# Six split tiles per piece instead of five in a graph layer with routed experts, and the work that moves with it

### What is the reference?

```python
h = item_feat @ W_item.T + b_item                 # 10000 x 128
b = layernorm(x) @ W_user.T + b_user              # 10000 x 128
x = x + relu(adj @ h + b)                         # adj 10000 x 10000, f32
t = layernorm(x)                                  # second norm
probs = softmax(t @ Wr + br)                      # 8 experts, the best 2 are taken
xn = layernorm(t)                                 # third norm
y  = gelu((xn * ln_g[e] + ln_b[e]) @ W1[e] + b1[e]) @ W2[e] + b2[e]
out = x + t_weighted_sum_of_the_two_experts(y)
```

### What was edited?

Six tiles of each piece are split instead of five, and TensorE adds seven whole tiles. ScalarE makes the high copies in two parts of three tiles. GpSimd makes the rests of the first five; VectorE makes the sixth, between the two halves of the next piece. The rows of the third norm, which VectorE wrote with eight operations per chunk, are written by ScalarE with four scaled copies and one plain copy, from a shift that VectorE computes; the last chunk keeps the old form. To make room, `xn2` uses the buffer of `xn1`, `xnT` that of `gT`, and `rem_T` and `rem_nat` share one tensor; `xnT` is written one piece later, and `early_table` moved one piece later and to another buffer.

```diff
-    SPLIT = 5
+    SPLIT = 6
+    PART = SPLIT // 2
...
-        rem_nat = sb("rem_nat", [BLK, R, BLK])
-        rem_T = sb("rem_T", [BLK, U])
+        rem = sb("rem", [2 * BLK, U])
+        rem_T = rem[0:BLK, :]
+        rem_nat = rem[BLK:2 * BLK, :].rearrange("p (r j) -> p r j", j=BLK)
...
-        xnT = sb("xnT", [P, U])
         gT = sb("gT", [P, U])
+        xnT = gT
         x1 = sb("x1", [P, U // P, D])
-        xn2 = sb("xn2", [P, U // P, D])
+        xn2 = xn1
...
+            def expert_rows(k1):
+                act.wait_ge(shift3_ready, k1.c + 1)
+                after(act, scattered[k1.s], k1.before * (4 * K * 16))
+                for t, t0, m in k1.tiles():
+                    ins = act.activation(rows[:, k1.s, t, 0, 0:D], xn2[:, t, :], ACT.Identity,
+                                         bias=shift3[:, t:t + 1], scale=rstds[2][:, t:t + 1])
+                ins.then_inc(rows_first, 1)
+                act.wait_ge(rows_first, k1.c + 1)
+                act.activation(rows[:, k1.s, :, 1, 0:D], rows[:, k1.s, :, 0, 0:D], ACT.Copy).then_inc(rows_made, 1)
...
-                        act.activation(adj_high[:, :, 0:k.n], adjT[:, i % TS, WHOLE:KP, 0:k.n], ACT.Copy
-                                       ).then_inc(adj_high_ready, 1)
+                        for a in range(0, SPLIT, PART):
+                            act.activation(adj_high[:, a:a + PART, 0:k.n], adjT[:, i % TS, WHOLE + a:WHOLE + a + PART, 0:k.n],
+                                           ACT.Copy).then_inc(adj_high_ready, 1)
...
-                    if i == 1 and k.there:
+                    if i == 2 and k.there:
 
                         act.wait_ge(xn1_turned, k.c + 1)
                         after(act, acc_done, k.c)
+                        after(act, g_turned, k.c)
                         act.activation(xnT[:, 0:k.n], ps_x[:, 0:k.n], ACT.Copy).then_inc(xnT_ready, 1)
+                    if i == 5 and k1.there:
+                        expert_rows(k1)
...
-                pool.wait_ge(adj_high_ready, k.c * PIECES + (i + 1))
-                for j in range(SPLIT):
+                for j in range(SPLIT - 1):
+                    if j % PART == 0:
+                        pool.wait_ge(adj_high_ready, k.c * (2 * PIECES) + (2 * i + j // PART + 1))
...
-                            pe.wait_ge(adj_rest_ready, k.c * (PIECES * SPLIT) + (i * SPLIT + j + 1))
+                            if j < SPLIT - 1:
+                                pe.wait_ge(adj_rest_ready, k.c * (PIECES * (SPLIT - 1)) + (i * (SPLIT - 1) + j + 1))
+                            else:
+                                pe.wait_ge(last_rest_ready, k.c * PIECES + (i + 1))
...
+            def last_rest(k, i):
+                dve.wait_ge(adj_high_ready, k.c * (2 * PIECES) + (2 * i + 2))
+                dve.tensor_tensor(adj_rest[:, i % TS, KP - 1, 0:k.n], adjT[:, i % TS, KP - 1, 0:k.n],
+                                  adj_high[:, SPLIT - 1, 0:k.n].bitcast(F32), ALU.subtract).then_inc(last_rest_ready, 1)
...
+                            if a == 0:
+                                last_rest(*((k, i - 1) if i else (k1, PIECES - 1)))
...
                     if i == 1 and k.there:
                         after(dve, xn1_turned, k.c)
+                        after(dve, xn2_turned, k.c - 1)
+                        after(dve, rows_made, k.c - 1)
                         normalise(0, xn1, xin[:, k.s, :, :], k, xn1_ready)
...
             def second_norm(k1):
                 after(dve, xn2_turned, k1.c)
+                dve.wait_ge(xn1_turned, CH if k1.last else k1.c + 2)
...
-                for t, t0, m in k.tiles():
+                if not k.last:
+                    after(dve, rows_made, k.c)
+                    dve.scalar_tensor_tensor(out=shift3[:], in0=mean_var[2][:, :, 0], scalar=-1.0, in1=rstds[2][:],
+                                             op0=ALU.mult, op1=ALU.mult).then_inc(shift3_ready, 1)
+                for t, t0, m in k.tiles() if k.last else []:
                     for n in range(K):
                         dve.tensor_scalar(rows[0:m, k.s, t, n, 0:D], xn2[0:m, t, :], mean_var[2][0:m, t, 0:1],
                                           rstds[2][0:m, t:t + 1], ALU.subtract, ALU.mult)
```

More of the change, by code:

```diff
@@ L116, in graph_moe_kernel @@
         adj_rest = placed("adj_rest", [P, TS, KP, U], adjT_at)
-        rem_nat = sb("rem_nat", [BLK, R, BLK])
-        rem_T = sb("rem_T", [BLK, U])
+        rem = sb("rem", [2 * BLK, U])
+        rem_T = rem[0:BLK, :]
+        rem_nat = rem[BLK:2 * BLK, :].rearrange("p (r j) -> p r j", j=BLK)
         xin = sb("xin", [P, 2, U // P, D])
         xn1 = sb("xn1", [P, U // P, D])
-        xnT = sb("xnT", [P, U])
         gT = sb("gT", [P, U])
+        xnT = gT
         x1 = sb("x1", [P, U // P, D])
-        xn2 = sb("xn2", [P, U // P, D])
+        xn2 = xn1
+        shift3 = sb("shift3", [P, 4])
         rows = sb("rows", [P, 2, U // P, K, ROW])
@@ L211, in graph_moe_kernel @@
         fill = spare[:, 3600:3600 + 4 * ROW].rearrange("p (t r) -> p t r", r=ROW)
-        over_early = gT[0:1, 0:E * CH].rearrange("p (e n) -> p e n", e=E)
-        past_early = gT[0:1, 192:192 + EARLY * E].rearrange("p (n e) -> p n e", e=E)
-        past_n_early = gT[0:1, 352:352 + EARLY * E].rearrange("p (n e) -> p n e", e=E)
+        over_early = xn2T[0:1, 0:E * CH].rearrange("p (e n) -> p e n", e=E)
+        past_early = xn2T[0:1, 192:192 + EARLY * E].rearrange("p (n e) -> p n e", e=E)
+        past_n_early = xn2T[0:1, 352:352 + EARLY * E].rearrange("p (n e) -> p n e", e=E)
         w_rest = placed("w_rest", [P, H], w_raw_at)
@@ L263, in graph_moe_kernel @@
         adj_rest_ready = sem("adj_rest_ready")
+        last_rest_ready = sem("last_rest_ready")
+        shift3_ready = sem("shift3_ready")
+        rows_first = sem("rows_first")
+        rows_made = sem("rows_made")
         rem_turned = sem("rem_turned")
@@ L782, in rstd @@
                 pool.wait_ge(ln_ve[n], k.c + 1)
+                if n == 2:
+                    after(pool, rows_made, k.c)
                 pool.tensor_tensor(rstds[n][:, 0:T], var_eps[n][:, 0:T], half_neg[:, 0:T], ALU.pow).then_inc(ln_rs[n], 1)
@@ L809, in dest_there @@
                 wait_alone(pool, w_rows_ready, k.c + 1)
+                if not k.last:
+                    wait_alone(pool, rows_made, k.c + 1)
                 wait_alone(pool, dest_ready, k.c + 1)
@@ L964, in step @@
                             pe.wait_ge(h_rest_ready, i + 1)
-                        pe.wait_ge(adj_high_ready, k.c * PIECES + (i + 1))
                         for j in range(SPLIT):
                             at = i * KP + WHOLE + j
+                            if j % PART == 0:
+                                pe.wait_ge(adj_high_ready, k.c * (2 * PIECES) + (2 * i + j // PART + 1))
                             pe.matmul(acc[k.s][:, 0:k.n], h_high[:, i, j, :], adj_high[:, j, 0:k.n],
@@ L1145, in step @@
                         columns()
-                    if i == 3 and k.fixed and k.c == LAST - 1:
-                        early_table()
                     if i == 1 and k3.there:
@@ L1153, in step @@
                         route_top(k2)
+                    if i == 4 and k.fixed and k.c == LAST - 1:
+                        early_table()
                     if i == 5:
@@ L1177, in second_norm @@
                 after(dve, xn2_turned, k1.c)
+                dve.wait_ge(xn1_turned, CH if k1.last else k1.c + 2)
+                if k1.last:
+                    dve.wait_ge(rows_made, k1.c)
                 normalise(1, xn2, x1, k1, xn2_ready)
@@ L1342, in _ @@
             chunks(dve, step, 6, 0)
+            last_rest(K19, PIECES - 1)
             def rows_full(k):
```

### What does the profiler show before the change?

One profiled execution on the slowest core, in us unless ns is written; L12 is line 12 of the kernel. 1 busy time (PEld: TensorE's weight loads), 2 busy tenths in 40 slices (PEclk: granted clock), 3 DMA queues, 4 the chain that ended last, 5 costly groups with the idle time before them and its releaser, 6 DMA issues.

```text
span 1762.0 us, 23491 instructions
## 1 busy us (share of the span) xinstructions
PE 1661.2 (94%) x6214; PEld 1043.2 (59%) x6214; DVE 1471.8 (84%) x2214; ACT 610.2 (35%) x556; POOL 1263.3 (72%) x1131
## 2 busy tenths in 40 slices
PE   5899999999999999999999999999999988999980
PEld 5555555555555555555555555555557766777760
DVE  2878898999999999999999999999988765777755
ACT  2322222222222222222222222222212766888860
POOL 0576668778678678678678678678677687788780
PEclk9999999999999999999999999999999999999995
DMA  9999999999999999999999999999976689777758
GB/s 239 292 335 320 319 330 313 353 335 326 350 331 332 347 341 338 334 337 340 333 337 343 332 338 339 333 335 337 338 239 186 199 266 274 243 237 237 239 166 354
DMA packets 367387, 538.14 MB, mean 305 GB/s; under 512 B 38664, under 2 KB 342368, under 8 KB 366560
## 3 DMA queue, kind: packets, MB, share of 16 engines
q1 hardware_dynamic: 221408, 301.85, 57.2%
q10 hardware_dynamic: 134848, 212.83, 36.8%
q0 software_dynamic: 11072, 22.76, 3.6%
HBM read 493.51 MB, written 43.83 MB: 305 GB/s over the span
## 4 chain that ended last, share of the span: by engine, by line
PE 72%; POOL 11%; issue 6%; DMA 5%; DVE 4%; ACT 1%; SPq 1%; POOLq 0%; DVEq 0%; ACTq 0%
PE bank L956 43%; POOL y_slots L857 8%; PE bank L973 7%; PE bank L968 7%; PE bank L970 7%; DMA y_far<-y_slots 2%; POOL adj_rest L794 1%; PE bank L996 1%; PE bank L434 1%; DMA nat<-in_adj 1%; PE bank L989 1%; DMA y_slots<-spare,place_now 1%; POOL expert_regions L803 1%; DVE adjT L1125 1%; PE bank L918 1%
## 5 line engine op out<-in xcount | busy, mean ns | idle before, releaser
L1125 DVE STREAM_TRANSPOSE adjT<-nat 128x3328 f32<-128x3328 f32 x238 | 835.3, 3547 | 100.1 <-PE bank L973 96.3
L794 POOL TENSOR_TENSOR adj_rest<-adjT,adj_high 128x512 fp32r<-128x512 f32 (+1 forms) x600 | 732.6, 1254 | 235.3 <-ACT adj_high L684 235.3
L956 PE MATMUL bank<-adjT,h_rows 128*128 128x512 f32 (+1 forms) x1920 | 831.1, 586 | 6.0 <-DVE h_rows L1096 4.1
L956 PEld LDWEIGHTS bank<-adjT,h_rows 128*128 128x128 f32 x1920 | 359.0, 190 | 419.3 <-issue 406.4
L684 ACT ACTIVATE adj_high<-adjT 128x2560 fp32r<-128x2560 f32 (+1 forms) x120 | 274.9, 2291 | 789.7 <-PE bank L973 776.8
L857 POOL DMA_INDIRECT y_slots<-spare,place_now x188 | 244.3, 1299 | 66.0 <-issue 56.9
L968 PE MATMUL bank<-adj_high,h_high 128*128 128x512 f32 (+1 forms) x600 | 278.5, 464 | 0.0
L973 PE MATMUL bank<-adj_rest,h_high 128*128 128x512 f32 (+1 forms) x600 | 233.8, 390 | 3.3 <-POOL adj_rest L794 2.0
L970 PE MATMUL bank<-adj_high,h_rest 128*128 128x512 f32 (+1 forms) x600 | 231.4, 386 | 0.0
L803 POOL DMA_INDIRECT expert_regions<-rows,dest x158 | 161.0, 1019 | 42.2 <-issue 39.0
L1047 PE MATMUL bank<-x_hi,w1s 128*128 128x512 f32 x376 | 141.6, 418 | 11.1 <-DVE x_lo L1357 11.1
(11 more groups left out here) (163 smaller groups left out, 1384.1 us busy)
## 6 DMA issues: line engine op xcount, KB each, us to landing
nat<-in_adj ACTq DMA_DIRECT2D x468, 416.0 KB, 8.6
nat<-in_adj SPq DMA_DIRECT2D x468, 416.0 KB, 8.2
w1s<-split_weights SPq DMA_DIRECT2D x47, 516.0 KB
w2s<-split_weights SPq DMA_DIRECT2D x47, 516.0 KB, 3.9
xs<-expert_regions SPq DMA_DIRECT2D x47, 260.0 KB, 4.1
y_near<-y_slots SPq DMA_DIRECT2D x3, 1792.0 KB, 10.3
xin<-in_x SPq DMA_DIRECT2D x19, 256.0 KB, 10.3
x_kept<-x SPq DMA_DIRECT2D x19, 256.0 KB, 9.1
```

The source lines that it names most:

```text
L794: pool.tensor_tensor(adj_rest[:, i % TS, WHOLE + j, 0:k.n], adjT[:, i % TS, WHOLE + j, 0:k.n], adj_high[:, j, 0:k.n].bitcast(F32), ALU.sub ...
L956: pe.matmul(acc[k.s][:, 0:k.n], h_rows[:, i * KP + j, :], adjT[:, i % TS, j, 0:k.n], start=(i == 0 and j == 0), stop=False)
L1125: dve.transpose(adjT[:, i % TS, :, a * BLK:b * BLK].rearrange("p k (r a) -> p r k a", a=BLK), nat[:, s, 0:b - a, :].rearrange("p r (k j) - ...
```

### How fast was the old version?

| what | value |
|---|---|
| time, median of three runs | 1767.79 us (1765.02 to 1791.56) |
| profiled execution, its own time | 1763.78 us |
| span of the profile | 1762.0 us |
| TensorE busy (PE) | 1661.2 us, 94% |
| VectorE busy (DVE) | 1471.8 us, 84% |
| GpSimd busy (POOL) | 1263.3 us, 72% |
| ScalarE busy (ACT) | 610.2 us, 35% |
| stretch 800 to 920 us: PE, DVE, ACT, POOL busy | 120.00, 109.58, 25.97, 94.40 us |
| same stretch: granted clock of TensorE | 1.00 of full speed |
| high copy of five tiles, ScalarE, line 684 | x120, mean 2.29 us |
| rest of one tile, GpSimd, line 794 | x600, mean 1.25 us |
| subtraction of 2048 columns in the experts' stage, VectorE, line 1421 | x47, mean 2.29 us |

### What did the forecast say?

The prediction took TensorE to bound the changed stage, with VectorE's added work mostly hidden in slack. It summed 1768 - 23 + 12 = 1757 us, and with small misses at chunk ends forecast 1760 us, range 1745 to 1790.

### Did it help?

Run time went up by 2.2%.

The changed kernel took 1806.32 us (median of four runs, 1801.59 to 1808.48) beside 1766.4 us for the kernel before: a ratio of 1.0221, 95% interval 1.0189 to 1.0253. It is slower, by about 39 us. Some executions of every kernel here are disturbed and take longer; the ratios leave these out and the medians include them, so the ratio is the number to go by.

What follows compares the result with a forecast made beforehand.

Steps and rivals of the forecast that it cites:

- TensorE's saving: One tile in each of 120 pieces, split instead of whole: 0.88 to 0.69 us, saving 0.19 us a piece, 23 us in all.
- The rest's own cost: VectorE's sixth rest, 512 columns: 0.57 us from the table, estimated 0.6 to 1.0 us beside GpSimd, 3.6 to 6.0 a chunk.
- the prediction's opposite case: Rest costs VectorE 1.3 us beside GpSimd, overruns slack by some 3 us: about 1805 us; slower by over 2% given 0.10.
- overrun its slack: VectorE's 3.8 us a chunk of waiting on TensorE was to shrink to about zero to two, mostly hiding the added work.
- The first norm in piece 0: Normalisation ends 0.43 us before TensorE turns its result; TensorE should stand 0.4 to 0.8 us a chunk, 8 to 16 in all.
- one of them hidden: Of the two rests now before the normalisation, one is hidden by VectorE's wait for TensorE.
- ScalarE's six-tile copy in two parts and its rows fit in its idle time.: On ScalarE, the copy in parts and the third norm's rows were to fit in idle time; no cost entered the sum.

### Why was the prediction wrong?

The main cause of the outcome is the sixth rest on VectorE. It took 1.18 us on average, VectorE stood another 2.1 us a chunk in front of ScalarE's copy for it, and it lengthened and delayed GpSimd's rests. TensorE then stood in two of a chunk's six pieces. Over 16 chunks piece 0 grew from 10.82 to 11.84 us and piece 4 from 11.14 to 12.66 us on average, while the other four became 0.07 to 0.19 us shorter. That sums to 1.92 us a chunk, 30.7 of the 37.7 us between the two traces. With the rest left out and TensorE's work unchanged, piece 4 was 11.0 us, and where the third norm's rows were on VectorE too, a chunk without a wait for a load took 65.70 us instead of 68.21.

Leaving the rest out brought back only about half of the loss, though: that kernel took 1.0108 times the time before, and 1.0117 with the rows on VectorE too. It ran into late loads, a second limit. With five split tiles this limit came with the high copy in two parts and was nearly gone with the copy in one. And 8.3 us arose at the end of the adj rows. Half of it stands beside VectorE's small table operations, which the change moved in front of a turning and a sixth rest that TensorE needed: TensorE was idle there for 6.0 us, against 1.85 us before.

Point by point:

- **TensorE's saving** was forecast at 0.19 us a piece, 23 us in all. Pieces without a new wait fell by 0.15 to 0.18 us. This term was right in kind and a little large; whole tiles start 0.86 us apart and not 0.88, which was busy time divided by a count.
- **The rest's own cost** was put at 0.6 to 1.0 us. It was 1.18 us on average, from 0.65 us to 1.79 us in a steady chunk, by when in a run of GpSimd's rests it began. This is a mis-sized term, and it is close to the 1.3 us for which the prediction's opposite case gave 1805 us. That the time came out there, 1806 us, is luck for that case, which had another route: VectorE didn't overrun its slack as a whole. Its turning still waited on TensorE for 29.7 us in a stretch of 720 us (41.4 us before). The rest's lateness hit two local deadlines.
- **The first norm in piece 0.** Two rests stand before it, and the prediction had "one of them hidden" and TensorE idle for 0.4 to 0.8 us in each chunk. The place was rightly picked; the piece became 1.0 us longer, and with the rest left out and no late load it was down to 10.87 us. The step left out that the rest needs ScalarE's copy, which at a chunk's start comes behind two evictions: 2.12 us of standing with half a piece still to turn. With the rest put behind both halves of the piece the kernel took 1788.8 us, 17.5 us less, of which piece 0 gave 0.3 us a chunk and piece 4 0.5 us or more.
- **GpSimd wasn't in the sum at all.** This is the step that failed most. Its five rests looked unchanged, but in piece 4 they start only after VectorE's routing values, and TensorE comes to them one whole tile (0.86 us) sooner. They began 0.76 us later and took 6.76 instead of 6.24 us, and the piece became 1.5 us longer on average. Without the sixth rest anywhere they began 2.84 us after TensorE's start (984.20 against 981.36) and took 6.27 us, and piece 4 had no stall. With all six on GpSimd the kernel took 1819.85 us.
- **"ScalarE's six-tile copy in two parts and its rows fit in its idle time."** True of ScalarE's time (busy 40% of the span), and wrong as a step, since it put the copy's parts at nothing. With five split tiles as before and the rows on VectorE, the copy in two parts made 1.015 of the time before and the copy in one part 1.0035; the turning's waits for loads were 28.9 and 1.2 us. In the changed kernel, whose VectorE is late anyhow, these waits are 4.0 us. They are a second limit behind the first: without the sixth rest, with the copy still in parts, the kernel remained 1.1% over the kernel before.
- **The moved table operations** weren't in the sum either. Beside their 6.0 us after and 1.85 us before, with five split tiles and the copy in one part TensorE was idle for 7.12 us there. This is read from the traces; the table wasn't put back by itself.

On the contention: VectorE's rest, like GpSimd's, is a TENSOR_TENSOR with both inputs in SBUF. All 96 of VectorE's rests between 187 and 1281 us fell within a run of GpSimd's rests, which take about 1.25 us each by themselves. Those that began 1.25 to 2.48 us into such a run all ended 3.03 to 3.13 us into it: 1.79 us long where GpSimd's second rest had just begun, 0.65 us where it was just ending. In piece 4 GpSimd's run of five grew by 0.5 us, from 6.24 to 6.76 us. So the two engines took turns here. The Trainium skill, page "SBUF — State Buffer", section "Who interferes with whom", says that "a DVE instruction with two SBUF inputs contends with a GpSimd instruction that reads SBUF". The trace agrees, with these numbers. The same section says that a VectorE instruction with at most one SBUF input, outside the modes that use both ports, doesn't contend with GpSimd. The trace agrees for the turning: one half took 3.60 to 3.65 us from 440 to 1160 us in every kernel here.

What stays open: neither six split tiles with the copy in one part nor a kernel with only the table put back was run, and why the loads land later with the copy in parts wasn't found.

### What carries over to other kernels?

An engine's mean slack doesn't say where new work may stand. Go through the stages one by one and ask, for each queue behind the new instruction, which deadline comes next; an instruction that waits for a third engine also holds up all that stands behind it. Making the bounding engine faster moves its deadlines forward on every engine that feeds it, also on those whose work is unchanged. And when the loads keep the DMA engines busy over nine tenths of the time, test each small shift of the schedule by itself, also one that only frees something sooner.

### What did the runs show of the hardware that wasn't expected?

Two subtractions on different engines took strict turns: VectorE's ended at nearly the same moment of GpSimd's run, 3.03 to 3.13 us after its start, whether it had begun 1.25 or 2.48 us after it.

A kernel with TensorE's work of before ran 1.1% slower (1.015 against 1.0035 of the time before) only because one ScalarE copy was cut in two. The loads moved 338 GB/s in the kernel before, in a stretch in which the DMA engines were never below nine tenths busy:

```profile
DMA packets 170313, 243.31 MB, mean 338 GB/s; under 512 B 17985, under 2 KB 165342, under 8 KB 170302
```

The runs that count in the ratio spread over 1774 to 1794 us for one kernel with the copy in two parts (five split tiles, ScalarE's rows), while 12 runs of the kernel before with only the remainder's buffers in one tensor lay within 1767 to 1774 us. Splitting an operation to start its reader sooner wasn't free with the DMA engines this busy.
